# A four-layer graph network on eight cores: offsets of the logits made by small products in a spare column of the bank, finer waits, another order of the queues

## The diff under test

The steps `offsets` leave VectorE and ScalarE and go to TensorE: one product (two in layer 0, the second adds the constant) of a matrix of signs with `kmax`, written to column N of the bank that already holds the rows; `logits` reads its offset there. The VectorE steps of one negation and three additions, and ScalarE's copy of them for graph 0, are gone. Norm semaphores count blocks (two to a graph) rather than graphs, and `aggregate` and `turn_x3` wait for the block that each product reads. ScalarE's `values` and `edges0` wait only for the `attend` units that read the heads they overwrite, not for all six of the graph two before. All the orders are new. Among what moves: `0:limits`, `1:limits`, `1:split0`, `0:split3`, `1:bias1` and `3:bias2` go from GpSimd to VectorE, `2:residual0`, `2:bias2` and `1:residual3` from VectorE to GpSimd; the layer 3 values of graph 3 come ahead of the copy of graph 2's output; `0:exponentials0` comes ahead of the second half of the value weights. The nine products of zeros ahead of `2:turn_out3` are gone, and the five ahead of `3:turn_K3` stand ahead of `2:turn_K3`.

```diff
 FILLERS = """
-    0:fold_qk=3 0:rows0=2 3:turn_K3=5 2:turn_out3=9"""
+    0:fold_qk=3 0:rows0=2 2:turn_K3=5"""
...
 def plan_banks():
...
-    for k, (g, name, args) in enumerate(program("tensor")):
+    claims = [step for step in program("tensor") if not step[1].startswith("offsets")]
+    for k, (g, name, args) in enumerate(claims):
...
-        offset = {s: two(f"offset{s}", [KROW + heads[s], 1]) for s in (0, 3)}
+        signs, const_signs = sb("signs", [KROW + H0, KROW + H0]), sb("const_signs", [KROW + H0, KROW + H0])
...
+                def offsets(g, s):                                   # on TensorE
+                    keys, h = slice(KROW, KROW + heads[s]), heads[s]
+                    column = bank(g, f"rows{s}")[:, N:N + 1]
+                    pe.wait_ge(sig.own_share_ready, 1)
+                    pe.wait_ge(sig.kmax_done[s], g + 1)
+                    mm = pe.matmul(column[0:KROW + h, :], signs[keys, 0:KROW + h], kmax[s][g % 2][keys, :],
+                                   start=True, stop=s == 3)
+                    if s == 0:
+                        pe.wait_ge(sig.qk_ready, 1)
+                        mm = pe.matmul(column[0:KROW + h, :], const_signs[keys, :], qk_const[keys, :], start=False, stop=True)
+                    mm.then_inc(sig.offset_done[s], 1)
...
                 def aggregate(g, name, src, written, own, done):
-                    pe.wait_ge(sig.norm[written], g + 1)
                     for n in range(NB):
                         for m in range(NB):
+                            pe.wait_ge(sig.norm[written], NB * g + max(m, n) + 1)
...
                 def turn_x3(g):
-                    pe.wait_ge(sig.norm["D"], g + 1)
                     for b in range(NB):
+                        pe.wait_ge(sig.norm["D"], NB * g + b + 1)
...
                 def values(g, c):                                    # on ScalarE
-                        act.wait_ge(sig.attn_done, last_attend(g - 2))
+                        act.wait_ge(sig.attn_done, attended(g - 2, range(4 * half, 4 * half + 4), range(NB)))
...
                 def edges(g, s, c):
-                            act.wait_ge(sig.attn_done, last_attend(g - 2))
+                            act.wait_ge(sig.attn_done, attended(g - 2, range(PAIR * c, PAIR * (c + 1)), range(NB)))
...
-                def offsets(g, s):                                   # on VectorE; one like it on ScalarE
-                    nc.vector.tensor_scalar(offset[s][p][keys, 0:1], kmax[s][p][keys, 0:1], -1.0, None, ALU.mult)
-                    for part in range(PARTS):
-                        rows = slice(part * QUAD, part * QUAD + heads[s])
-                        last = nc.vector.tensor_scalar(offset[s][p][rows, 0:1], kmax[s][p][keys, 0:1], const, None, ALU.add)
...
-                    nc.vector.tensor_scalar(logs[s][p][:, :], src[0:KROW + heads[s], 0:N], offset[s][p][:, 0:1],
+                    nc.vector.tensor_scalar(logs[s][p][:, :], src[0:KROW + heads[s], 0:N], src[0:KROW + heads[s], N:N + 1],
                                             CLAMP / (1 - slope[s]), ALU.add, ALU.min).then_inc(sig.logits_ready[s], 1)
...
# orders, the parts at the start and at the end
     scalar
-        0:offsets0 0:value_weights/1 0:value_weights/0 0:exponentials0 0:values/2 1:exponentials0 0:factors0 ...
+        0:value_weights/1 0:exponentials0 0:value_weights/0 0:factors0 0:values/2 1:exponentials0 0:values/1 0:edges0/0 ...
-        ... 3:factors3 2:values3 3:edges3/0 2:out3_T 3:values3 3:edges3/1 3:out3_T
+        ... 3:factors3 2:values3 3:values3 3:edges3/0 2:out3_T 3:edges3/1 3:out3_T
     vector
-        ... 1:logits0 0:bias_terms/3 2:kmax0 0:bias0 2:offsets0 2:logits0 0:weights0/0 0:weights0/1 0:weights0/2 3:kmax0 ...
+        ... 0:qk3_weights 0:limits 1:kmax0 1:logits0 0:bias_terms/3 1:split0 2:kmax0 0:bias0 1:limits 0:weights0/0 2:logits0 ...
     gpsimd
-        0:split0 0:own_terms 0:limits 1:split0 1:limits 2:limits 3:limits 0:x_terms 1:x_terms 0:bias_rest 2:split0 0:residual0 ...
+        0:split0 0:x_terms 2:limits 1:x_terms 0:bias_rest 2:split0 0:residual0 0:own_terms 0:rsqrt/T 3:split0 ...
```

More of the change, by code:

```diff
@@ L55 @@
     tensor="""
[L56 to L69, removed]
+        0:fold_qk 0:fold_qk3 0:rows0 0:fold_values/1 0:offsets0 0:fold_values/0 0:turn_K0 1:rows0 0:values/2 1:offsets0
@@ new lines @@
+        0:values/1 0:spread0/0 2:rows0 0:spread0/1 0:fold_bias 0:values/0 0:values/3 1:values/0 2:offsets0 1:values/3
+        0:spread0/2 0:spread0/3 1:turn_K0 1:values/1 3:rows0 0:attend/0 0:attend/1 1:values/2 3:offsets0 0:attend/3
+        1:spread0/1 0:attend/2 1:spread0/0 2:values/1 1:spread0/3 0:attend/4 1:spread0/2 2:values/2 2:turn_K0
+        0:attend/5 2:values/3 2:values/0 1:attend/1 1:attend/0 2:spread0/0 2:spread0/1 1:attend/2 1:attend/3
+        2:spread0/3 1:attend/5 3:values/1 1:attend/4 2:spread0/2 3:values/2 0:aggregate1 3:values/3 3:spread0/1
@@ new lines @@
+        0:hidden1 3:values/0 3:turn_K0 2:attend/1 2:attend/0 0:project1 2:attend/2 3:spread0/0 2:attend/3 3:spread0/3
+        1:aggregate1 2:attend/5 3:spread0/2 2:attend/4 1:hidden1 0:aggregate2 3:attend/0 0:hidden2/1 1:project1
+        3:attend/2 3:attend/1 0:hidden2/0 3:attend/3 3:attend/4 2:aggregate1 3:attend/5 1:aggregate2 2:hidden1
+        1:hidden2/1 0:turn_silu/1 2:project1 0:turn_silu/0 1:hidden2/0 0:project2 3:aggregate1 2:aggregate2 3:hidden1
+        2:hidden2/0 3:project1 0:turn_x3 1:turn_silu/0 1:turn_silu/1 0:rows3 2:hidden2/1 0:offsets3 1:project2
@@ L70 @@
+        3:aggregate2 0:values3 0:turn_K3 3:hidden2/1 3:hidden2/0 0:spread3/1 1:turn_x3 2:turn_silu/0 2:turn_silu/1
+        1:rows3 2:project2 3:turn_silu/1 1:offsets3 3:turn_silu/0 0:spread3/0 3:project2 1:values3 1:turn_K3 2:turn_x3
+        1:spread3/1 2:rows3 0:attend3 2:offsets3 3:turn_x3 1:spread3/0 0:turn_out3 3:rows3 2:turn_K3 3:offsets3
+        2:spread3/1 2:values3 3:values3 2:spread3/0 3:turn_K3 1:attend3 3:spread3/0 1:turn_out3 2:attend3 3:spread3/1
         2:turn_out3 3:attend3 3:turn_out3""",
@@ L77 @@
[L77 to L81, removed]
@@ L99 @@
-    gpsimd="""
[L100 to L104, removed]
+        0:value_weights/1 0:exponentials0 0:value_weights/0 0:factors0 0:values/2 1:exponentials0 0:values/1 0:edges0/0
@@ new lines @@
+        0:edges0/1 0:values/0 0:bias_high 0:values/3 2:exponentials0 1:values/0 0:edges0/2 1:values/3 0:edges0/3
+        1:factors0 0:bias_middle 1:values/1 1:edges0/1 1:values/2 1:edges0/0 2:values/1 1:edges0/3 1:edges0/2
+        2:factors0 2:values/2 2:values/3 3:exponentials0 0:tanh0 2:values/0 2:edges0/0 2:edges0/1 0:norm/T 2:edges0/3
+        3:values/1 0:sum1 2:edges0/2 1:tanh0 3:values/2 3:values/3 3:factors0 0:relu1 3:edges0/1 3:values/0 1:norm/T
+        3:edges0/0 1:sum1 3:edges0/3 1:relu1 0:sum2 3:edges0/2 2:tanh0 0:squares/1 2:norm/T 0:squares/0 2:sum1
@@ new lines @@
+        0:tanh2/1 1:sum2 0:tanh2/0 2:relu1 3:tanh0 1:squares/1 0:silu_T/1 0:silu_T/0 1:squares/0 3:norm/T 3:sum1
+        1:tanh2/1 2:sum2 1:tanh2/0 3:relu1 2:squares/0 0:x3_T 1:silu_T/0 1:silu_T/1 2:squares/1 0:exponentials3
+        2:tanh2/0 3:sum2 0:factors3 2:tanh2/1 3:squares/1 0:values3 3:squares/0 1:x3_T 2:silu_T/0 2:silu_T/1 3:tanh2/1
+        3:tanh2/0 0:edges3/1 3:silu_T/0 1:exponentials3 3:silu_T/1 0:edges3/0 2:x3_T 1:factors3 1:edges3/1 1:values3
+        3:x3_T 0:out3_T 2:exponentials3 1:edges3/0 2:factors3 2:edges3/1 3:exponentials3 2:edges3/0 1:out3_T 3:factors3
@@ new lines @@
+        2:values3 3:values3 3:edges3/0 2:out3_T 3:edges3/1 3:out3_T""",
+    vector="""
+        0:qk_weights 0:bias_terms/0 0:kmax0 0:bias_terms/1 0:logits0 0:bias_terms/2 0:qk3_weights 0:limits 1:kmax0
+        1:logits0 0:bias_terms/3 1:split0 2:kmax0 0:bias0 1:limits 0:weights0/0 2:logits0 0:weights0/1 0:weights0/2
+        3:kmax0 0:weights0/3 0:head_sum/0 3:logits0 0:head_sum/1 1:weights0/0 1:weights0/1 0:head_sum/2 1:weights0/3
+        1:weights0/2 1:head_sum/0 0:moments/T 2:weights0/0 1:head_sum/1 1:head_sum/2 2:weights0/1 2:weights0/2
+        1:residual0 2:weights0/3 1:moments/T 3:weights0/1 0:residual1 2:head_sum/0 0:moments/C 2:head_sum/1 0:norm/C
+        3:weights0/0 1:bias1 2:head_sum/2 3:weights0/2 1:residual1 2:moments/T 1:moments/C 3:weights0/3 3:head_sum/0
+        0:gate/1 1:norm/C 3:head_sum/1 0:gate/0 0:silu/1 3:head_sum/2 0:silu/0 2:bias1 3:moments/T 0:bias2 2:residual1
+        2:moments/C 1:gate/0 1:gate/1 2:norm/C 0:residual2 0:moments/D 0:norm/D 1:silu/0 1:silu/1 3:residual1
+        3:moments/C 0:kmax3 2:gate/0 0:logits3 2:gate/1 3:norm/C 0:split3 1:residual2 1:moments/D 2:silu/0 1:norm/D
+        2:silu/1 3:gate/1 3:gate/0 1:kmax3 3:silu/1 3:silu/0 2:residual2 1:logits3 2:moments/D 3:bias2 0:weights3/1
+        3:residual2 2:norm/D 3:moments/D 0:weights3/0 2:kmax3 3:norm/D 1:weights3/1 2:logits3 0:normalise3 3:kmax3
+        1:weights3/0 3:logits3 2:weights3/1 0:moments/F 2:weights3/0 0:norm/F 1:normalise3 3:weights3/0 1:moments/F
```

(78 more changed lines are left out.)

21 lines of the change are left out of this document (removed).

## The computation

```python
# layer 0, 8 heads of 128
feat_proj = (feats @ fc_w + fc_b)                # split into heads
logits = feat_proj @ q_w + q_b + swap(feat_proj @ k_w + k_b)
masked = leaky_relu(logits + (1 - adj) * -1e9, 0.01)
out = sigmoid((softmax(masked) @ feat_proj) @ fp_w + fp_b + feats)
x = layernorm(x + out)
# layer 1
x = layernorm(x + relu(((1 + eps) * x + adj @ x) @ W1 + b1) @ W2 + b2)
# layer 2
h = silu(rmsnorm((epsilon * x + adj @ x) @ W1 + b1, rms_weight))
x = layernorm(x + h @ W2 + b2)
# layer 3, 4 heads of 32, leaky_relu slope 0.2
e = leaky_relu(e_i + e_j);  e = where(adj > 0, e, -9e15)
x = layernorm(x + softmax(e) @ h)
```

## The kernel as it stood

| what | before |
|---|---|
| time, median of 3 runs | 136.64 us (135.57 to 136.76) |
| the profiled execution | 136.41 us, span 134.6 us on the slowest core |
| spans of the eight cores | 132.8 to 134.6 us |
| granted clock of TensorE, mean by core | 0.957 to 0.98 |
| PE (TensorE) busy | 119.6 us, 89%, 772 instructions |
| DVE (VectorE) busy | 114.4 us, 85%, 405 instructions |
| ACT (ScalarE) busy | 92.5 us, 69%, 227 instructions |
| POOL (GpSimd) busy | 61.2 us, 45%, 100 instructions |
| chain that ended last | PE 68%, POOL 12%, ACT 7%, DVE 6%, issue 4% |

### Its profile

The page is one execution under the profiler, slowest core; times in us unless marked ns, Lnnn a source line. Parts: engine busy times, 40 slices in busy tenths (PEclk is TensorE's granted clock), DMA queues, the critical chain, the costliest instruction groups (busy, mean ns, idle before and its releaser), DMA issues.

```text
span 134.6 us, 2695 instructions; the slowest of 8 cores (132.8 to 134.6 us)
## 1 busy us (share of the span) xinstructions
PE 119.6 (89%) x772; PEld 90.7 (67%) x772; DVE 114.4 (85%) x405; ACT 92.5 (69%) x227; POOL 61.2 (45%) x100
## 2 busy tenths in 40 slices
PE   6999999949999999999999999999997695969810
PEld 2379554937868966999969978788586563644410
DVE  5418739997999999999999986969889899999981
ACT  4004789937998999979825457746699769996500
POOL 2000499995300690395445247935641626370341
PEclk9995999995999999999999999999999999999975
DMA  3999992000000000000000000000000000000112
GB/s 102 207 235 246 241 323 74 5 0 0 2 0 5 0 0 2 0 7 0 0 0 5 0 0 2 2 5 0 0 0 0 0 5 0 2 0 0 39 39 78
DMA packets 4573, 5.47 MB, mean 41 GB/s; under 512 B 336, under 2 KB 3920, under 8 KB 4560
## 3 DMA queue, kind: packets, MB, share of 16 engines
q1 hardware_dynamic: 4560, 5.32, 14.6%
HBM read 4.79 MB, written 0.52 MB: 40 GB/s over the span
## 4 chain that ended last, share of the span: by engine, by line
PE 68%; POOL 12%; ACT 7%; DVE 6%; issue 4%; POOLq 1%; DVEq 0%; ACTq 0%
PE bank L523 18%; PE bank L535 6%; PE bank L510 5%; POOL limit L1109 5%; PE bank L562 5%; PE bank L607 4%; PE bank L493 3%; PE bank L634 3%; PE bank L553 3%; PE bank L570 3%; PE bank L579 3%; PE bank L544 3%; PE bank L473 2%; PE bank L484 2%; PE bank L454 2%
## 5 line engine op out<-in xcount | busy, mean ns | idle before, releaser
L726 ACT ACTIVATE Wt<-bank,minus_E,E 128x256 f32<-128x256 f32 x96 | 45.7, 584 | 0.5 <-PE bank L493 0.2
L974 DVE SCALAR_TENSOR_TENSOR Wt<-Wt,E,limit 128x256 f32<-128x256 f32 x96 | 41.2, 495 | 0.0
L523 PEld LDWEIGHTS bank<-G,Wt 128*128 128x128 f32 x256 | 31.8, 198 | 4.6 <-DVE logs L920 2.2
L523 PE MATMUL bank<-G,Wt 128*128 128x129 f32 x256 | 33.2, 283 | 1.9 <-DVE logs L920 1.9
L510 PE MATMUL bank<-Wp,xT 128*128 128x512 f32 x32 | 15.9, 599 | 0.0
L996 DVE SCALAR_TENSOR_TENSOR zsum<-bank,rden,zsum 128x128 f32<-128x128 f32 x56 | 15.5, 343 | 0.3
L1175 POOL TENSOR_TENSOR row_R<-row_R 40x256 f32<-40x256 f32 (+1 forms) x8 | 6.6, 825 | 19.8 <-ACT row_R L698 19.7
L493 PE MATMUL bank<-row_R,select 72*128 72x256 bf16 x48 | 9.2, 282 | 2.0 <-ACT minus_E L712 1.0
L664 ACT COPY G<-bank 128x512 f32<-128x512 f32 x16 | 9.5, 605 | 1.0 <-PE bank L510 1.0
L493 PEld LDWEIGHTS bank<-row_R,select 72*128 72x128 bf16 x48 | 4.3, 99 | 6.9 <-issue 3.0
L579 PEld LDWEIGHTS bank<-late_sb,silT 128*128 128x128 f32 x64 | 7.6, 191 | 1.1 <-issue 1.0
(11 more groups left out here) (137 smaller groups left out, 237.2 us busy)
## 6 DMA issues: line engine op xcount, KB each, us to landing
adjT<-adjT SPq DMA_DIRECT2D x4, 256.0 KB, 10.1
late_sb<-late SPq DMA_DIRECT2D x1, 833.0 KB, 11.9
rows_sb<-row_pack SPq DMA_DIRECT2D x1, 704.0 KB, 11.2
xT<-xT SPq DMA_DIRECT2D x4, 128.0 KB, 8.1
fpw_sb<-fpw SPq DMA_DIRECT2D x1, 512.0 KB, 6.8
x_in<-x SPq DMA_DIRECT2D x4, 128.0 KB, 10.5
out<-x SPq DMA_DIRECT2D x4, 128.0 KB, 1.8
fold_sb<-fold SPq DMA_DIRECT2D x1, 320.0 KB, 4.2
```

Source lines behind the costliest of these rows:

```text
L523: mm = pe.matmul(out_bank[:, k:k + GV], Wt[p][:, m, h, n * P:(n + 1) * P], G[p][:, m, h, :], start=m == 0, stop=m == NB - 1)
L726: nc.scalar.activation(weight_buffer[s][p][:, m, h, :], bank(g, f"spread{s}", c)[:, k * N:(k + 1) * N], ACT.Relu, scale=E[s][p][:, m, h:h ...
L974: nc.vector.scalar_tensor_tensor(out=w, in0=w, scalar=E2[s][p][:, m, h:h + 1], in1=limit[g][:, m, :], op0=ALU.add, op1=ALU.min).then_inc(s ...
```

## Timing with the edit

About level: a run takes 0.42% less time than it did.

| what | before | after |
|---|---|---|
| time, median of 20 runs each | 136.75 us | 136.19 us |
| ratio after/before | | 0.9958, 95% interval 0.9938 to 0.9978 |
| the profiled execution | 136.41 us, span 134.6 | 135.84 us, span 134.1 |
| spans of the eight cores | 132.8 to 134.6 us | 131.5 to 134.1 us |
| DVE busy | 114.4 us | 114.7 us |

The change took 0.4% off, 0.6 us, where 3.2 were forecast. The interval leaves out 1, so the gain is real, but small. The first clue is in the list of cores of the kernel after.

What follows compares the result with a forecast made beforehand. GpSimd's chain of waits was taken to bound the start, TensorE the middle (no gain) and VectorE the end. Sum: 2.2 + 1.2 + 0.4 - 0.6 = 3.2 us less, 133.4 us, range 130.6 to 136.2.

Steps and rivals of the forecast that it cites:

- GpSimd's limits bound the start, and TensorE can take back its waits there: Start, up to about 33 us: limits off GpSimd let edge weights start 2 to 3 us sooner; TensorE regains some 2 us.
- ... and a little clock: 2.2 us: Start, up to about 33 us: TensorE takes back at most its waits and a little granted clock, together 2.2 us.
- The end gives 1.2 us from VectorE and 0.4 from the zeros: End, 105 to 121 us: three offsets steps and one residual leaving VectorE save 1.2 us; dropping nine zero products, 0.4 us.
- The eight steps cost TensorE 0.6 us: TensorE's queue: eight offsets steps each wait for a maximum, two in full stretches, giving back 0.6 us.
- The warning sentence: TensorE behind late maxima, VectorE behind first limits, last products at lower clock: 138.2 us; chance 0.08 for slower by over 1%.

## Looking back

### Why the prediction was wrong

**The main cause of the outcome.** The change does save time on a typical core, but the time is that of the slowest of eight. The cores of the changed kernel end in two groups, with medians of 131.6 and 134.1 us. Those of the upper group, two to six in each execution, are in the profiled execution the ones that get the lower of the clock's two levels (1.2 GHz, granted clock 0.50) for 6.8 us in the head instead of 3.4. What brings that second stretch about is the first offsets step on TensorE, small products with one output column each, set between the halves of the folded values. With that one step of the eight back on VectorE and nothing else altered, no core of the profiled execution was low for 6.8 us, all 40 core spans lay at 130.7 to 132.2 us and the kernel took 133.71 us, ratio 0.9802 (0.9763 to 0.984), against 136.19 us and 0.9958 with it on TensorE. So about four fifths of the gain of the change were given back by one of its own steps: 1.56 of 1.98 per cent. Of the 2.5 us between the groups the second stretch itself makes about 1.7: two cores of the changed kernel whose clock fell at nearly the same moment, at 8.7 us for 3.4 us and at 9.0 us for 6.8 us, ended at 132.0 and 133.8 us. The rest goes with the later fall. The step also had a plain price: a core low from 7.8 us for 3.4 us took 131.6 us with it on TensorE and 130.8 us without.

**"GpSimd's limits bound the start, and TensorE can take back its waits there": right, as far as the waits go.** The 5.5 us step of limits left the chain of waits, GpSimd's share of it fell from 12% to 0, and TensorE's busy time from 18 to 33.3 us rose from 13.26 to 15.30 us of 15.3. That edge weights would start 2 to 3 us sooner did not come true on the slowest core (20.53 us, before 20.95); on two cores whose clock fell alike, at 8.6 us, they start 1.8 us sooner (20.2 to 18.4 us). What the limits alone are worth was not tried. Nor were they the only part of the change at work before 90 us. The finer waits on norms and on the heads already attended, to which the prediction gave no price, are worth about 1 us: with the coarse ones back, the two groups of cores lay at 132.7 and 134.9 us, TensorE waited 0.7 us for ScalarE's edge weights, and on a core with the same low clock (7.7 to 11.1 us) the first product of `turn_x3` of graph 0, the mark used below, came at 86.81 us, not 85.80. The ratio of that run, 0.9988 (0.9938 to 1.0037), does not show it by itself, since in one of its four undisturbed executions no core fell into the upper group.

**"... and a little clock: 2.2 us": the step that failed.** The mark, at the end of the stretch in which TensorE never rests, came only 0.5 us sooner on the slowest core, at 88.34 us, before 88.81. I took the lower clock in the head for something that could only be won back. From 18 to 33.3 us it was, from a mean of 0.92 to 1.00; but as much was lost ahead of it, from 9 to 18 us, where the mean fell from 0.81 to 0.62. Both slowest cores spend 6.8 us of the head at the lower clock, before in two pieces, from 10.4 and from 30.8 us, now in one from 9.9 us. The second piece moved to a dearer place. Before, a core that had it at 30 us reached the mark at 88.60 us, one without it at 88.05: at most 0.6 us, in a stretch where TensorE had 2 us of waits. Now a core with it reaches the mark at 87.97 us, one without it at 86.28: 1.7 us, where TensorE has none. On two cores whose clock fell alike in both kernels, at 8.6 us for 3.4 us, the mark came 1.35 us sooner (87.57 to 86.22), after paying 1.5 us for the small products (below). So it was the clock that the term had wrong and not the waits.

**"The end gives 1.2 us from VectorE and 0.4 from the zeros": did not show.** From that mark to the end both kernels take 45.8 us on their slowest cores. Of the steps that the prediction took off VectorE's full stretch, 105 to 121 us, only two lay in it, at 110.0 and 113.9 us, not three. Over the whole kernel VectorE lost seven offsets steps of 0.6 us each and its busy time still rose, 114.4 to 114.7 us, as limits, splits and bias steps came to it and the edge weights went from a mean of 495 ns to 524. The move was not idle: with all offsets steps back on VectorE in the new order the kernel took 138.14 us, 2.2 us more, all of it behind the mark (48.5 us, not 45.7), where TensorE gets through fewer products behind VectorE's longer list and its clock drops too. By the busy times, the relief was spent on the steps that moved in. How much the nine zeros cost was not tried by itself.

**"The eight steps cost TensorE 0.6 us": mis-sized.** With every small product made twice the kernel took 1.3% or 1.8 us more (ratio 1.0088 after 0.9958), 1.5 us of it before the mark. I had counted waits for the maximum; the trace shows no idle time of TensorE ahead of these products. What costs is the products themselves, each in two passes with a weight load to each: 0.45 us for the two products of layer 0 where TensorE never rests.

**The warning sentence** (TensorE behind late maxima, zeros gone, lower clock at the last products, 138.2 us) did not come true, though it had the lower clock as the means, at the wrong end of the kernel: on the slowest core the clock stayed up until past 129 us, before and after. The products alone, set into the old order, took 141.5 us, ratio 1.0341 (1.0318 to 1.0363), with the clock low for up to 10.2 us in the head and for 3.4 or 6.8 us more from about 115 us.

Not settled: why the second stretch follows only on cores whose clock drops late, at 9 us and after, and what it is in the small products that brings it about. Three wide products of zeros set right behind them did not bring the clock back sooner (136.45 us, and the cores at 134.5 us remained), and with every small product made twice one core that dropped at 9.0 us was low for 3.4 us only.

### What to carry to other kernels

- Where the time is that of the slowest of eight cores, list the cores before anything else. Two tight groups with different mean clocks meant here that a few microseconds early on decided the time. Then compare cores whose clock fell at the same moment, or the moment is taken for the effect.
- Products with one column are not free filler for TensorE: here they cost 0.45 us for two in a full stretch, and the first two, set into the head, went with a second 3.4 us of low clock on the slowest cores. Give the first of them, where the other engine has slack, to that engine, and keep the rest: that kernel was 2.0% faster than before, the whole change 0.4%.
- What the lower clock costs depends on where it falls: 3.4 us of it cost at most 0.6 us where TensorE had waits, and 1.7 us where it had none.
- An order of steps and the split of work between engines are one decision: the same products were worth 2.2 us in the new order and cost 3.4% in the old.

### What the runs showed of the hardware

- The granted clock has two levels in all these rows, 0.50 and 1.00, and stretches of the lower one, but for the last at the end of the span, came in lengths of about 3.4, 6.8 and 10.2 us (core 3 of the changed kernel: 9.9 to 16.7 us; core 5: 8.6 to 12.0 us). The Trainium skill, "TensorE: Matmul & The Clock Gate", Part 1 (The HAM clock gate), calls the ratio binary, half rate or full; the rows agree.
- In the changed kernel the second 3.4 us of low clock cost a core about 1.7 us: core 2, low from 8.7 us for 3.4 us, had the mark at 86.28 and ended at 132.0 us; core 0, low from 9.0 us for 6.8 us, had it at 87.97 and ended at 133.8 us. The Trainium skill, "TensorE: Matmul & The Clock Gate", section Terms, sets the penalty at the low time times one less the ratio, by which 3.4 us more would be an estimate of 1.7 us; this pair agrees. The kernel before does not: there the second 3.4 us, at 30 us, cost at most 0.6 us, and the measurement decides.
- The eight cores run the same program and differ in when their clock drops first, between 7.7 and 9.9 us in the profiled execution of the changed kernel. Those that dropped at 9 us or later in the changed kernel had the second stretch.
- A busy TensorE is not a working one: from 9.9 to 16.7 us core 3 is at 100% and has 26 matmuls, at a granted clock of 0.50; in the kernel whose first two one-column products are gone, core 2 is at 100% too and has 32 in the same time, at a mean of 0.78.
